# GpSimd posts indirect transfers in groups of eight and waits for each group to land

## The diff under test

GpSimd waits, before it posts the next group, until every transfer of the group before has landed: groups of eight in the trees' scatters, in the value gathers (two groups of four) and in both mixtures. The value gathers also wait for the last key gathers. In the trees' loop the row steps begin at dense chunk 26 instead of 23; `LAST`, the number of steps behind it, was 64 - 23 + 5 = 46 and stays 46, so the loop is three passes longer.

```diff
@@ Router.scatter (first mixture)
         for c in choices:
+            u = 2 * b + c
+            if u:
+                pool.wait_ge(self.scattered.sem, self.scattered.after(self.BT * u - 1))
             for j in range(self.BT):
@@ trees
-    ROWS_FROM = 23
-    LAST = NM - ROWS_FROM + 5
+    ROWS_FROM = 26
+    LAST = 46
@@ trees, GpSimd
                 for t in range(NT):
+                    if t and t % 8 == 0:
+                        pool.wait_ge(scattered[r].sem, scattered[r].after(t - 1))
+                    elif r and t == 0:
+                        pool.wait_ge(scattered[0].sem, scattered[0].after(NT - 1))
                     pool.indirect_dma_start(out=slots[r][:, :], out_offset=bass.IndirectOffsetOnAxis(ap=slot[:, r, t:t + 1], axis=0),
                                             in_=xn[:, t, :], in_offset=None).then_inc(scattered[r].sem, 16)
...
             pool.wait_ge(stored[1].sem, 16 * NQ)
+            for u in range(2):
+                pool.wait_ge(k_in[u].sem, k_in[u].after(NG // 2 - 1))
             for g in range(NG):
+                if g and g % 2 == 0:
+                    pool.wait_ge(v_in[g - 2].sem, 16 * GT)
+                    pool.wait_ge(v_in[g - 1].sem, 16 * GT)
                 for t in range(GT):
@@ routed (second mixture), GpSimd
                 pool.wait_ge(copied.sem, copied.after(b))
+                if b:
+                    pool.wait_ge(scattered.sem, scattered.after(2 * BT * b - 1))
                 for c in range(2):
```

## The program it belongs to

```
# trees (layer 0): three trees q, k, v send a token to one of 16 leaves each
leaf = walk(x_norm, node_w, node_b)          # 4 binary decisions
out  = relu(x_norm @ w1[leaf] + b1[leaf]) @ w2[leaf] + b2[leaf]
x   += softmax(q @ k.T) @ v                  # q, k, v are the three trees' outs
# first mixture (layer 1): 8 experts, top 2, and a shared expert for all tokens
x   += shared(x_norm) + sum_{top 2} gate * gelu(x_norm @ ew1 + eb1) @ ew2 + eb2
# second mixture (layer 3): 8 experts, top 2, no shared expert
```

## Where the time went without the edit

| what | value |
|---|---|
| median of 3 runs | 2447.25 us |
| the profiled execution's own time | 2444.76 us |
| its span | 2443.0 us |
| PE busy | 1783.7 us (73%) |
| DVE busy | 1336.7 us (55%) |
| ACT busy | 1101.9 us (45%) |
| POOL busy | 746.8 us (31%) |
| trees' scatters (L1735), 64 posts | 62.6 us busy, mean 978 ns |
| trees' value gathers (L1751), 32 posts | 30.2 us busy, mean 944 ns |
| first mixture's scatters (L358), 64 posts | 62.3 us busy, mean 973 ns |
| second mixture's scatters (L3105), 64 posts | 62.1 us busy, mean 970 ns |

### One profiled run, no edit

How to read it: one execution, slowest core, us unless ns; L and a number is a source line. 1 busy time by engine, 2 the same in 40 slices (tenths; PEclk the granted TensorE clock), 3 DMA queues, 4 the chain that set the end, 5 groups by cost and what they waited for, 6 DMA issues and landing times. The chain is left out here.

```text
span 2443.0 us, 39516 instructions
## 1 busy us (share of the span) xinstructions
PE 1783.7 (73%) x14484; PEld 1216.3 (50%) x14484; DVE 1336.7 (55%) x3646; ACT 1101.9 (45%) x2273; POOL 746.8 (31%) x718
## 2 busy tenths in 40 slices
PE   4886635549867798676699578687878868842995
PEld 2554524215434466454489555355545545542774
DVE  3887597302212576555233446686439969963233
ACT  3774522113332576763144234576347747710331
POOL 1233101540252332225335300332123322156353
PEclk9988876769987799887799879799979979965997
DMA  4111460213530500201257500100000010011224
GB/s 157 82 82 82 129 209 22 60 58 99 160 106 15 220 17 3 64 32 36 81 162 234 186 0 1 35 33 14 1 3 2 2 35 28 10 41 54 67 77 139
DMA packets 145171, 173.18 MB, mean 71 GB/s; under 512 B 21074, under 2 KB 120594, under 8 KB 144050
## 3 DMA queue, kind: packets, MB, share of 16 engines
q1 hardware_dynamic: 125252, 129.09, 16.7%
q0 software_dynamic: 13248, 28.21, 3.4%
q10 hardware_dynamic: 6480, 13.37, 1.5%
HBM read 126.84 MB, written 79.05 MB: 84 GB/s over the span
## 5 line engine op out<-in xcount | busy, mean ns | idle before, releaser
L1151 PE MATMUL a_AV<-a_vx,a_pT 128*64 128x18 f32 (+1 forms) x3072 | 114.0, 223 | 32.7 <-DVE a_two L821 14.8
L1013 ACT ACTIVATE a_e<-a_e 128x512 f32<-128x512 f32 x192 | 110.2, 622 | 60.5 <-DVE a_e L843 60.4
L1151 PEld LDWEIGHTS a_AV<-a_vx,a_pT 128*64 128x64 f32 x3072 | 104.9, 145 | 61.9 <-issue 27.8
L2055 PE MATMUL f_Y<-f_h,f0w 128*128 128x512 f32 x128 | 79.0, 702 | 71.7 <-ACT f_h L1936 61.1
L1138 PE MATMUL a_TP<-ident,a_e 128*128 128x128 f32 x768 | 108.7, 286 | 19.5 <-ACT a_e L1013 18.9
L1018 ACT COPY a_pT<-a_TP 128x512 f32<-128x512 f32 x192 | 103.5, 588 | 41.2 <-PE a_TP L1138 41.1
L843 DVE TENSOR_TENSOR a_e<-a_S,a_mx 128x1024 f32<-128x1024 f32 x96 | 117.3, 1221 | 2.9
L1138 PEld LDWEIGHTS a_TP<-ident,a_e 128*128 128x128 f32 x768 | 89.3, 146 | 57.9 <-ACT a_e L1013 47.8
L1127 PE MATMUL a_S<-a_kbd,a_qT 64*64 64x512 f32 x768 | 115.5, 677 | 1.0 <-issue 0.6
L1936 ACT ACTIVATE f_h<-f_H,f_b 128x512 f32<-128x512 f32 x64 | 44.0, 687 | 151.8 <-PE f_H L2046 81.0
L3606 POOL DMA_INDIRECT f_back<-f_ys,f_row x78 | 74.7, 957 | 115.2 <-DVE f_ys L3695 103.3
(11 more groups left out here) (544 smaller groups left out, 4685.3 us busy)
## 6 DMA issues: line engine op xcount, KB each, us to landing
f_wt<-in_f_ew SPq DMA_DIRECT2D x39, 584.0 KB
f_slots<-in_blank SPq DMA_DIRECT2D x1, 18576.0 KB
f_wt<-in_f_leaf SPq DMA_DIRECT2D x94, 98.0 KB
f_xs<-f_slots SPq DMA_DIRECT2D x47, 144.0 KB
memory_x_k<-w_stage ACTq DMA_DIRECT2D x24, 256.0 KB, 3.1
f_slots<-in_blank SPq DMA_DIRECT2D x1, 5760.0 KB
f_xs<-leaf_slots SPq DMA_DIRECT2D x22, 256.0 KB
leaf_out<-f_ys SPq DMA_DIRECT2D x22, 256.0 KB
```

The costliest lines, as they stand in the source:

```text
L1013: act.activation(eh, eh, ACT.Exp).then_inc(weights.sem, 1)
L1151: last = pe.matmul(AV[64 * c:64 * c + 64, 2 * hp * W1:2 * (hp + 1) * W1], pT[:, hp, 64 * c:64 * c + 64], vx[:, g % 2, t, c, 2 * hp:2 * hp ...
L2055: ins = pe.matmul(Y[:, :], w2[:, c, :], h[:, m % 2, :], start=False, stop=c == NC - 1)
```

## Measured

The edit saved 3.5% of the run time.

The changed kernel takes 2362.34 us, the median of 4 runs (2358.7 to 2364.45); before, in the same comparison, 2444.4 us. The ratio is 0.9654, 95% interval 0.9616 to 0.9691: 82 us less.

What follows compares the result with a forecast made beforehand. The prediction took the stage to be bound by the other engines' holds during long runs of GpSimd posts. Gains of 40, 20 and 16 us less 1 us lost sum to 75 us, giving 2372 us, range 2335 to 2425 us.

Steps and rivals of the forecast that it cites:

- the holds, not the posts, bind the stage: Trees: posts every 1.26 us do not bound the stage; other engines crawling during long runs do, TensorE standing 36.2 and 18.0 us.
- transfers pile up and the landing waits empty the pile: Long runs of GpSimd posts: transfers pile up ahead of something all engines need, and waiting for landings empties the pile.
- a hold comes some 10 to 20 us into a run: Runs of scatters and value gathers: each hold comes some 10 to 20 us in and ends near the last post.
- 40 us in the trees up to the row steps: Trees' scatters: some 54 us lost by TensorE, rows start near 495 to 515 us instead of 561; 40 us counted as gain.
- 20 us in the value gathers: Trees' value gathers: of about 28 us lost between 716 and 752 us, 20 counted as gain; gathers get 5 us longer.
- 1.3 us more for each group: Groups of posts: a landing comes 2.27 us after its post began, so each costs about 1.3 us beyond the usual 0.3.
- 16 us in the first mixture and 1 us lost in the second: Mixtures: 16 us gained where ScalarE's late results hold TensorE; 1 us lost where GpSimd is already the chain.
- The way to the other side: Holds come inside groups of eight too, nothing is recovered, 25 landing waits of 1.3 us give 2480 us; slower: 0.05.
- The place of the row steps: Trees' loop, row steps begun at dense chunk 26 instead of 23: the prediction gave this no term in its sum.

## Looking back

### Why the prediction was right on the time and wrong on the cause

The forecast was 2372 us, range 2335 to 2425 us, and the changed kernel took 2362.34 us.

- **Main cause.** Once GpSimd has posted indirect transfers back to back for a while, one each 1.26 us, the other engines get hardly anything started; a break of about 1.5 to 2.2 us after every eighth post ends nearly all of that. In the trees before the change, in the 62 us from 469 to 531 us, ScalarE started 5 instructions and TensorE was busy 8.70 us; with the change TensorE is busy 56.34 us of the same stretch. Beside the scatters TensorE stood because ScalarE's results came late. In the value gathers TensorE was held itself: before the change its matmuls from 741.35 to 751.85 us started one by one, 2.10 to 2.80 us apart. The trees' waits are worth about 60 us (2421.22 us with the waits only in the mixtures, against 2362.34 us), and with each of them replaced by a 1.67 us GpSimd operation that waits for nothing, the kernel took 2346.68 us. With an operation of 1.04 us instead it took 2375.89 us, so a shorter break gives less.
- **That the holds, not the posts, bind the stage: right.** The posts became slower, 91.5 us for the trees' 64 scatters instead of 81.8 us, and the trees ended 66 us sooner.
- **That transfers pile up and the landing waits empty the pile: wrong.** This is the step that failed. Right after the trees' 64 unbroken posts of the kernel before, 32 packets were left in GpSimd's DMA queue, which is one transfer of 64, and a landing took 2.26 us with the waits as against 2.27 us without; there is no pile to see. An eighth of the bytes in as many posts left the kernel at 2444.59 us against 2439.04 us. And a break with no landing wait does at least as well as the wait. The Trainium skill, in DMA: Bandwidth & Descriptors, section Anatomy of one DMA, gives a fixed cost of about 2.0 us for a transfer that GpSimd posts, most of it the receipt of the write; the 2.26 us here agree. The time came out right because a landing wait is also a break, and of a sufficient length; as far as the pile goes, that is luck.
- **That a hold comes some 10 to 20 us into a run: half right.** In the value gathers it came after 12 us (the run of posts starts at 704.09 us, TensorE stops at 716.38 us), in the scatters only after 26 us (442.59 and 469.09 us).
- **40 us in the trees up to the row steps: right.** The first row step starts at 507.9 us instead of 560.9 us (495 to 515 us was expected), the last one 37.4 us earlier. The later place of the row steps in the loop hides a part: with that alone the last row step started at 697.9 us, 9.1 us later than before, so the scatters' waits brought 46.5 us there. At the first row step it was 60 us on this count, and some 14 us went again in between: the scatters, over at 524 us before, now run on to 533 us beside the first row steps, and ScalarE waits up to 6.50 us there.
- **20 us in the value gathers: right.** From the last row step to the last value product the stretch shrank from 101.9 to 72.5 us. With the row steps alone moved it took 92.8 us, and with the waits at the value gathers taken out of the changed kernel 93.1 us, so these waits gave 20 us of it and the move 9 us. The whole kernel took only 11 us more without them, 2373.5 us, as other stretches were shorter in that run.
- **1.3 us more for each group: misread, and near by luck in the scatters.** A landing of 2.27 us less the post of 0.96 us is a break of 1.3 us in all, which is only 1.0 us more than the usual 0.3 us. The scatters' breaks measured 1.53 to 2.15 us, on average 1.4 us more than usual. In the value gathers the price was too low: the posts last 47.5 us instead of 39.7 us (forecast 5 us more), with breaks of 2.33 to 4.04 us.
- **16 us in the first mixture and 1 us lost in the second: right.** They are 18 us and 1.6 us; in the profiles of four further kernels with the same waits in the mixtures the first gave 22 to 25 us. In the first mixture the hold of 17.79 us that ScalarE had before 1194.7 us is gone, while the one ahead of it outlived the change (14.55 us before 1101.3 us, against 15.03 us before 1171.7 us), although a landing wait lies inside it, so a single break does not always do.
- **The way to the other side**, holds within groups of eight that leave nothing gained, did not come: TensorE's longest idle time beside the trees' scatters is 3.35 us.
- **The place of the row steps** was rightly left out of the sum: it alone gave 2443.36 us against 2441.32 us.

What stays open is what the posts take from the other engines. The bytes of the transfers do not explain it, and the transfers do not pile up: about two are in flight, by a landing of 2.27 us and a post each 1.26 us. Whether these two hold the others or the posting itself does, no run separates, since a break long enough to free the others also lets the transfers land. The trace shows no fetch of code that the others could have waited for: between 465 and 531 us of the kernel before it has these queues and no packet of the instruction queues, while ScalarE's steps still came, 8 to 20 us apart.

```profile
q0 software_dynamic: 1536, 3.15, 14.0%
q1 hardware_dynamic: 3648, 2.01, 11.2%
```

The Trainium skill, in Runtime: NRT & Kernel Launch, section Instruction fetch mechanics, says that a sequencer fetches its code in blocks of 16 KiB over a DMA queue of its own; by that, no block came in these 66 us.

Whether a slower rate of posts without long breaks would help was not shown, and groups of other sizes than eight were not tried.

### What to carry to other kernels

Look at what the other engines do while GpSimd posts a long run of indirect transfers: an engine that is off the chain can hold all the rest without any wait naming it, and the rows show it only as idle time before ScalarE's or TensorE's next instruction. If they crawl, break the run: after every eight posts of the trees, a wait for the landing gave about 60 us here for some 18 us more of GpSimd's time, and a GpSimd operation of 1.67 us in its place did no worse. So useful work can go into the break if there is some, since the landing itself need not be awaited.

### What was not expected of the hardware

A short GpSimd instruction between two posts is not a break: with a write of 0.11 us ahead of every post most posts stayed 1.26 us apart, and TensorE had a hold of 25.90 us. That hold ended when GpSimd was held up itself and posted 2.80 us apart, at 488.31, 491.11 and 493.90 us.

The held engines do not stop, they go on in even steps. With the trees' scatters cut to 16 of 128 columns, four ScalarE activations started exactly 14.00 us apart (481.72 to 523.72 us); with the waits at the value gathers taken out, TensorE's matmuls started 2.80 us apart, at 700.51, 703.31 and 706.11 us. In the kernel before, ScalarE's starts from 466.05 to 529.77 us lie 8.41, 10.50, 19.61, 14.00 and 11.20 us apart. To within 0.01 us all of these are whole multiples of 0.70 us. And SyncE took 66.55 us to issue the trees' first 16 weight loads, against 21.65 us with the change. What sets these steps no run shows.
